# New places in the order tables of an attention loop: where scores, value products and copies stand in even and odd steps

**Profile.** One profiled execution on the slowest core, in us unless ns is written; L12 is line 12 of the kernel. 1 busy time (PEld: TensorE's weight loads), 2 busy tenths in 40 slices (PEclk: granted clock), 3 DMA queues, 4 the chain that ended last, 5 costly groups with the idle time before them and its releaser, 6 DMA issues.

```text
span 626.2 us, 12716 instructions
## 1 busy us (share of the span) xinstructions
PE 572.7 (91%) x3562; PEld 389.5 (62%) x3562; DVE 480.4 (77%) x1679; ACT 353.3 (56%) x868; POOL 365.3 (58%) x478
## 2 busy tenths in 40 slices
PE   4979978889999999999999999999999898999991
PEld 4757656655555565666565566556655445999991
DVE  6478765985889798889888889889866784777770
ACT  4942443174776767667767757677766554232320
POOL 3300475475888788666676676676653231477673
PEclk9999999986999999999999999999999987999995
DMA  9516566786777778676877767786779843233332
GB/s 286 215 72 197 153 188 180 193 230 140 171 175 195 175 191 206 151 166 178 196 167 177 172 150 187 177 195 151 164 169 229 205 171 86 53 33 34 31 32 21
DMA packets 51371, 97.99 MB, mean 156 GB/s; under 512 B 7158, under 2 KB 26486, under 8 KB 51176
## 3 DMA queue, kind: packets, MB, share of 16 engines
q1 hardware_dynamic: 33368, 71.97, 48.6%
q10 hardware_dynamic: 11440, 20.60, 9.8%
q0 software_dynamic: 6496, 4.62, 5.8%
HBM read 26.40 MB, written 19.87 MB: 74 GB/s over the span
## 4 chain that ended last, share of the span: by engine, by line
PE 73%; ACT 7%; DMA 7%; DVE 6%; issue 3%; SPq 2%; POOL 1%; ACTq 0%; DVEq 0%
PE bank L2017 15%; PE bank L1932 13%; PE bank L1689 13%; DMA KQ<-dkq 5%; PE bank L1997 4%; PE bank L1675 3%; PE bank L1698 3%; ACT prob L1899 3%; PE bank L533 3%; PE bank L1985 2%; PE bank L1944 2%; PE bank L1942 2%; PE bank L1943 2%; PE bank L485 2%; PE bank L487 1%
## 5 line engine op out<-in xcount | busy, mean ns | idle before, releaser
L1727 DVE CUSTOM_DVE_ANT_0 scratch<-bank,late 128x512 bf16<-128x512 f32 (+3 forms) x512 | 234.2, 485 | 42.8 <-PE bank L1689 38.5
L1899 ACT ACTIVATE prob<-bank 128x512 f32<-128x512 f32 (+3 forms) x512 | 206.2, 437 | 87.4 <-PE bank L2017 84.6
L2017 PE MATMUL bank<-KQ 98*128 98x256 f32 (+2 forms) x512 | 184.6, 379 | 8.4 <-ACT prob L1899 7.5
L1689 PE MATMUL bank<-KQ 96*128 96x256 f32 (+2 forms) x512 | 165.6, 371 | 6.6 <-DMA KQ<-dkq 2.5
L1780 POOL TENSOR_SCALAR_AFFINE_SELECT prob<-prob 128x256 f32<-128x256 f32 x256 | 105.0, 415 | 110.9 <-ACT prob L1899 110.5
L2017 PEld LDWEIGHTS bank<-KQ 98*128 98x128 f32 x512 | 98.0, 193 | 77.3 <-ACT prob L1899 60.8
L1689 PEld LDWEIGHTS bank<-KQ 96*128 96x128 f32 x512 | 96.4, 192 | 64.4 <-issue 29.3
L1932 PE MATMUL bank<-prob,v_all 128*9 128x384 f32 (+11 forms) x1024 | 97.0, 454 | 0.9 <-POOL prob L1780 0.6
L1791 POOL DMA_INDIRECT out<-ye,token x38 | 59.3, 1562 | 36.3 <-DVE ye L2185 17.0
L466 POOL DMA_INDIRECT sorted_x<-xn,pos x32 | 31.8, 993 | 50.8 <-DVEq L1224 44.6
L1620 POOL TENSOR_TENSOR dkq<-tk,dkq 128x512 fp32r<-128x512 f32 x30 | 38.5, 1285 | 20.1 <-ACT dkq L1639 20.1
(11 more groups left out here) (177 smaller groups left out, 913.8 us busy)
## 6 DMA issues: line engine op xcount, KB each, us to landing
KQ<-dkq SPq DMA_DIRECT2D x192, 256.0 KB, 3.9
stk<-latent ACTq DMA_DIRECT2D x39, 256.0 KB, 5.0
latent<-qkH SPq DMA_DIRECT2D x8, 512.0 KB, 2.8
latent<-qkL SPq DMA_DIRECT2D x8, 512.0 KB, 4.0
sorted_x<-pad_sb SPq DMA_DIRECT2D x10, 260.0 KB, 3.8
stk<-latent SPq DMA_DIRECT2D x9, 256.0 KB, 5.4
x<-in_x SPq DMA_DIRECT2D x8, 256.0 KB, 5.8
out<-x SPq DMA_DIRECT2D x8, 256.0 KB, 5.0
```

The lines of the kernel that those rows point to most:

```text
L1689: nc.tensor.matmul(score_bank(k)[:, 0:w], KQ[0:KROWS, m % SLOTS, 1, T * b + P * q:T * b + P * (q + 1)], KQ[0:KROWS, m % SLOTS, 0, T * b:T ...
L1727: nc.vector.tensor_tensor_reduce(scratch[:, i % 2, 0:w], score_bank(k)[:, 0:w], mask[:, T - w:T], 1.0, MASKED, ALU.add, ALU.max, mx[:, m % ...
L1899: nc.scalar.activation(prob[:, n % 4, cell, at:at + PW[j]], ST[i % 2][:, lo - q0:T - q0], ACT.Exp, scale=SCALE).then_inc(exp_done, 1)
L2017: nc.tensor.matmul(ST[b][:, 0:T - q0], KQ[0:SROWS, n % SLOTS, 0, T * b + P * j:T * b + P * (j + 1)], KQ[0:SROWS, n % SLOTS, 1, T * b + q0: ...
```

**Timings so far.**

| what | value |
|---|---|
| median of 3 runs | 623.02 us (622.6 to 628.8) |
| the profiled execution, its time | 627.89 us |
| its span, first to last instruction | 626.2 us |
| busy in the span: PE, DVE, ACT, POOL | 572.7, 480.4, 353.3, 365.3 us |
| chain that ended last, by engine | PE 73%, ACT 7%, DMA 7%, DVE 6% |

**Reference program.**

```
q_lat, k_lat, v_lat = q @ q2l_w.T + q2l_b, k @ kv2l_w.T + kv2l_b, v @ kv2l_w.T + kv2l_b   # 32 latents a head
q_lat = q_lat * cos + _rotate_half(q_lat) * sin        # the same for k_lat
q_for_k = q_lat @ wqk_w.T + wqk_b
att = jnp.einsum('bhql,bhkl->bhqk', q_for_k, k_lat) * L ** (-0.5)
att = softmax(where(causal, att, -inf))
y = (jnp.einsum('bhqk,bhkl->bhql', att, v_lat) @ l2o_w.T + l2o_b)   # heads put together
return y @ cproj_w.T + cproj_b
```

**Patch.** Only tables change. No instruction is added, removed or resized, and the prologue, the epilogue and all semaphores stay. The lines of the kernel after are one higher than before, since a line is broken in two.

```
-TENSOR_ORDER = ('SSTSTTTSSTSTSTST', 'SSSTTTSTSTTSSSTT')
-MAX_T_AT, PROJECT_AT, YT_AT, LATENT_AT, SUMS_AT, OUT_AT = ((4, 3), ((6, 16), (4, 16)), (8, 14), (12, 13),
-                                                           (1, 9), (6, 5))
+TENSOR_ORDER = ('SSTTSTTSSTSTSTST', 'SSTSTTTSSTTSSTST')
+MAX_T_AT, PROJECT_AT, YT_AT = (4, 1), ((9, 16), (5, 12)), (8, 13)
+LATENT_AT, SUMS_AT, OUT_AT = (13, 15), (1, 9), (0, 8)
 VALUE_GROUPS = (3, 3, 2)
 VALUES_AT = {(0, 5): ((2, True, False),),
-             (0, 8): ((3, False, False),),
-             (1, 2): ((0, False, False),),
-             (1, 5): ((1, False, True),)}
-MAX_LOW_AT, OUT_ADD_AT, ROPE_AT, SUMS_USED_AT = (2, 2), (3, 3), ((5, 8), (2, 8)), 5
-MAX_HIGH_AT, Y_COPY_AT, YT_COPY_AT, HIGH_K_AT, HIGH_Q_AT = (1, 0), (1, 6), 4, ((4, 6), (3, 3)), (6, 6)
+             (1, 0): ((0, False, False),),
+             (1, 5): ((1, False, False),),
+             (1, 16): ((3, False, True),)}
+MAX_LOW_AT, OUT_ADD_AT, ROPE_AT, SUMS_USED_AT = (1, 1), (0, 5), ((5, 8), (1, 8)), 5
+MAX_HIGH_AT, Y_COPY_AT, YT_COPY_AT = (1, 0), (1, 8), 4
+HIGH_K_AT, HIGH_Q_AT = ((6, 8), (1, 6)), (7, 7)
```

**Outcome.** Faster: a run takes 1.4% less time than it did.

The changed kernel takes 613.1 us (median of 15 runs, 610.1 to 618.1), the kernel before 624.5 (15 runs beside it); the ratio is 0.986, 95% interval [0.983, 0.989]. The ratio is formed from undisturbed runs alone, so it is not that of the two medians. Forecast were 614.1 us and a ratio of 614.1 / 623.0 = 0.986.

A forecast was written before the change was run, and what follows sets the result against it. TensorE was taken as the bound, with waits to remove. Sums -3.4, output product -3.7, yT -1.3, key cast -1.5, last steps +1.0 make -8.9: 623.0 becomes 614.1 us; final range 604 to 624 (forecast's own 607 to 620).

The forecast's parts named there:

- Plain pairs, forecast 0: Pairs without sums or output work: even step loses 0.22, odd step gains 0.21 us, so nothing changes.
- (a): Odd step: T4 waits for T2's exp, 0.20 us idle; T4 and T5 take 0.72 for 0.30; stays in plain pairs.
- (b): Odd step: T6 and T7 take 0.56 in place of 0.35 us; the 0.21 goes.
- T4 of the even step: With V128 gone from between T2 and T4, T4 ends later: loss 0.22 us, bounds 0 and 0.62.
- Sums, forecast -0.38 each: Next even step's scores stop waiting for VectorE's maxima after normalising; nine pairs, -3.4 us, bounds 0 and -3.4.
- The 0.22 that yT was to fill at T4: Even step: yT transposes (0.44 us) fill the new 0.22 loss, six times: -1.3 us, bounds 0 to -1.3.
- Output product, forecast -0.62: Moved between T2 and T4, it fills 0.20 idle and 0.42 wait; six times: -3.7 us, bounds -2.6 and -3.7.
- Key cast, forecast -1.5: Cast placed after exps five and six, so ScalarE's DMA waits mostly vanish; 4 x 0.38 us, bounds 0 and -3.0.
- Last steps, forecast +1.0: Behind 455 us projections no longer cover the even step by 0.24; four even steps, +1.0 us, bounds 0 to +1.0.
- ScalarE did not become late in even steps: Rival: ScalarE reaches T2's exp late, even step loses all of 0.62; 630.3 us, chance 0.12.
- VectorE's lateness, the no-change rival: Odd step's first rotation waits for its projection, delaying maxima; 15 pairs each keep 0.38: 619.8 us, chance 0.18.
- The case in which all is hidden: Rival: T4's load in the even step slips in without loss, 32 x 0.22 = 7.0 us less: 607.1 us, chance 0.12.

The follow-up runs named there:

- the repeat: The changed kernel run once more, unchanged, with a second trace; 613.8 us, ratio 0.982 to the kernel before.
- T6 and T7 apart: The kernel before with the last score of odd steps put between the last two transposed scores; 623.8 us, ratio 0.996.
- the three places moved: The kernel before with key cast, output product and its addition later, and the odd order's end changed with its projection; 618.2 us, ratio 0.995.

**Why the prediction was right.**

The time came out within 1 us of the forecast, and the main mechanisms are those it named, most of them shown by a run that moved one of them. The sizes were less good, and their errors cancel.

**What the moves give by themselves, and together.** Cast, output product and the odd step's end give 5.0 of the 9.15 us without the even step's new order; the changed odd step with the even step of before gives 4.0, and the changed kernel with V128 alone put back (and the copy of the sums with it) 5.15 (the chance in step 11 is in all three). So the last 3.6 to 4.0 us need V128 at the head of the even step. That one round does there what the forecast gave the sums alone: it puts 0.66 us between the odd step's last score and the first that needs its maxima, and it stands in the time of T7's exp. Without it, what TensorE saves in the odd step (0.21 at T6 and T7, 0.56 of the output product's 1.07) is lost again, to VectorE in the tables of before and with the even step of before, and to T1's wait in the plain pairs of the run that puts V128 alone back.

**Plain pairs, forecast 0.** (a) stayed, (b) went, and T4 of the even step lost 0.17: 0.04 gained by these. The late plain pairs, of steps 33, 45 and 49, show 0.04 to 0.09. The mean of 0.12 comes from the earlier ones, some of which took 11.7 to 11.8 before; in steps 3, 5 and 17 0.10 to 0.12 goes with the key cast alone, and for this the forecast had no term.

**Sums, forecast -0.38 each.** The cause is right: with the normalisation gone the whole 0.36 goes (in one pair). The term was too large, and by two causes. In the six pairs without yT "0.66, more than the 0.38 asked for" held at the head of the even step, where VectorE's lateness went from some 0.35 to 0.03. Yet 0.19 was gained in place of 0.38, since the query product became 0.15 longer and the fifth score's wait costs 0.04 more than T4 gives back. In the three pairs with yT there was less to win than the forecast took from the one pair in the earlier trace rows. The chain of the kernel before, in the even step of such a pair:

```profile
351.19 0.34 PE bank L1689 x2
...
351.77 0.34 PE bank L1689
```

The first two scores are not late there, and the third loses 0.12. The 0.22 that yT was to fill at T4 is not gained in these pairs either: T4 takes 0.12, but the query product 1.10.

**What T4 gives, the query product takes.** In the even steps of the changed kernel T4 and the query product take 0.29 + 0.86 = 1.15 us in plain pairs, 0.12 + 1.01 = 1.13 with sums and 0.18 + 0.96 = 1.14 with the output product alone. With yT they take 0.12 + 1.10 and up to 0.07 of idle time. So in these pairs what T4 no longer loses is paid at the query product. With V128 put back ahead of T4 both are short (0.12 and 0.86), so it is no fixed sum. No row names what holds the query product, and the cause stays open.

**Output product, forecast -0.62.** The wait at T4 and T5 was right. Missing was the product's own wait for the low maxima, 0.27 of the 1.16 us which I read as work; with it -0.86 is reached where VectorE leaves it (the changed kernel), -0.53 where it doesn't (the run of the product alone).

**Key cast, forecast -1.5.** It became -2.7 for the four pairs, inside its bounds of 0 and -3.0, of which some 0.8 is the chance in step 11. The price was taken from the one pair in the rows, and the early ones cost more.

**Last steps, forecast +1.0.** Their four pairs hold output work too, for which the forecast had counted -1.5. The repeat shows -1.8 in all, so the +1.0 was not there. The first profile has +1.25. Both wait at the same place for the maxima of a late step, which come by DMA; the first T behind it in TensorE's timeline, first profile and then repeat, and one stretch of the first profile behind it (columns as in the earlier trace rows):

```profile
476.42 0.64 PE L2018 MATMUL bank<-KQ 98*128 98x512 f32 x2 [1.06 <-DMA KQ<-mxT]
476.09 0.62 PE L2018 MATMUL bank<-KQ 98*128 98x512 f32 x2 [0.30 <-DMA KQ<-mxT]
478.00:480.00 2.00, 2.00 (x13) 1.26 (x6) 1.07 (x6) 0.76 (x2) 0.38 (x1) 0.50 0.51 140
```

The longer wait itself costs 0.7 us. The rest of the 3.0 us between the two profiles is TensorE's clock: behind that wait the granted clock falls to 0.64 and then 0.50 (1.2 GHz) and is back at 1.00 from 484 us, while it stays at 1.00 in the repeat. TensorE had stood still for 0.24 and 1.06 us just before it fell, in the repeat for 0.33 and 0.30. The wait isn't the change's alone: the chains of the output product alone, of T6 and T7 apart and of the three places moved show this transfer in their last steps too. Why it took longer in one run stays open.

**The rivals.** ScalarE did not become late in even steps: T2 to T4 lose 0.17, not 0.62. VectorE's lateness, the no-change rival, came in part. Six of the twelve waits that are left for score loads are those of the fifth score, 0.21 in each pair with sums and no yT; pairs with yT or output work have no such wait there. What it named, the odd step's first rotation waiting for its projection, is there in the pair with sums of the kernel after:

```profile
411.45 0.75 DVE L1714 SCALAR_TENSOR_TENSOR tq<-bank,late 128x512 f32<-128x512 f32 x1 [0.20 <-PE bank L1676]
```

From here VectorE works without a break until behind the fifth score, whose load waits about as long, 0.21; that the one comes from the other was not tested. The Trainium skill (TensorE: Matmul & The Clock Gate, spec table at the head) calls VectorE's queue strictly first in, first out. The trace agrees: two finished scores (their matmuls end at 410.55 and 410.96) wait for their maxima while VectorE stands for these 0.20 us.

**The case in which all is hidden.** For it the forecast takes 0.22 off all 32 pairs, though its own sum had that filled by yT in six; by its rows this case is 608.4, not 607.1. The forecast doesn't hang on it.

**What to carry to other kernels.**

A gap on the bounding engine is worth what lies between it and the next wait: take the partner's work out (or move the gap) and look one step on, where the second engine catches up. A filler that belongs to no chain, such as V128 here, should stand where two waits meet; moved back, it opened the one in plain pairs and the other in pairs with sums. Before you call an instruction's length its work, look at the weight load that goes ahead of it: a load held by a semaphore makes the matmul behind it look long.

**What the runs showed of the hardware.**

A weight load that a wait holds shows up in the time of its matmul: a score's takes 0.19 us in the timeline, is hidden behind the matmul before it when nothing holds it, and T4 and T5 take 0.72 us when held by an exp and 0.30 when not. And late pair lengths repeat to 0.03 us from run to run while whole times spread over 1.3%: the pair of step 49 took 11.55, 11.55 and 11.54 us in three profiled runs (the changed kernel twice, and with the output product back), where the times of the changed kernel's whole runs lie between 610 and 618. Pairs near a late DMA don't repeat like that: step 13 took 11.64, 12.09 and 11.90 in the same three. So compare the same pair in several runs before a difference of 0.05 us is believed.
